# Two graph layers on 8 cores: split products taken term by term, a bias cast moved to ScalarE, new orders of work

## What was changed

`project` can take its nine matmuls term by term instead of slice by slice, and calls a function ahead of the second and third term. q and k, f and h use it: they wait for the high halves before the first term, and for a low half ahead of the term that reads it. v and gate are as before. The high half of the gate's bias rows is cast by ScalarE instead of VectorE. All four lists of steps are new, with new banks for TensorE's steps, and two "keep" more.

```diff
-            def project(dst, left, right, begun=False):
-                for kt in range(KT):
-                    for n, (a, b) in enumerate(THREE):
-                        last = te.matmul(dst, left(a, kt), right(b, kt), start=(kt + n == 0 and not begun),
-                                         stop=(kt == KT - 1 and n == 2))
+            def project(dst, left, right, begun=False, halves=None):
+                if halves is None:
+                    order = [(kt, n) for kt in range(KT) for n in range(3)]
+                else:
+                    order = [(kt, n) for n in range(3) for kt in range(KT)]
+                for i, (kt, n) in enumerate(order):
+                    a, b = THREE[n]
+                    if halves is not None and kt == 0 and n > 0:
+                        halves(n)
+                    last = te.matmul(dst, left(a, kt), right(b, kt), start=(i == 0 and not begun),
+                                     stop=(i == len(order) - 1))
                 return last
...
# qk
-                    if not_seen(s_xlo[t], GROUP):
-                        te.wait_ge(s_xlo[t], GROUP)
+                    if not_seen(s_xhi, GROUP * (t + 1)):
+                        te.wait_ge(s_xhi, GROUP * (t + 1))
                     if t == 0:
-                        if not_seen(s_wlo, i + 1):
-                            te.wait_ge(s_wlo, i + 1)
+                        if not_seen(s_whi, i + 1):
+                            te.wait_ge(s_whi, i + 1)
+                    def low_halves(n):
+                        if n == 1:
+                            if not_seen(s_xlo[t], GROUP):
+                                te.wait_ge(s_xlo[t], GROUP)
+                        elif t == 0:
+                            if not_seen(s_wlo, i + 1):
+                                te.wait_ge(s_wlo, i + 1)
...
# f (h alike, with s_x1hi and s_x1lo)
-                    if not_seen(s_clo, k + 1):
-                        te.wait_ge(s_clo, k + 1)
+                    if not_seen(s_chi, k + 1):
+                        te.wait_ge(s_chi, k + 1)
+                    def low_half(n):
+                        if n == 2:
+                            if not_seen(s_clo, k + 1):
+                                te.wait_ge(s_clo, k + 1)
...
# ScalarE
+                elif name == "gate_hi":
+                    if not_seen(s_gb, 16):
+                        act.wait_ge(s_gb, 16)
+                    act.activation(gate_rows[:], gate_bias, ACT.Copy).then_inc(s_ghi, 1)
...
# VectorE
                 elif name == "gate_rows":
-                    if not_seen(s_gb, 16):
-                        dve.wait_ge(s_gb, 16)
-                    dve.tensor_copy(gate_rows[:], gate_bias).then_inc(s_ghi, 1)
...
# orders: ScalarE, start
-        ("xhi", 0), ("whi", 0), ("xhi", 1), ("whi", 1), ("qkout", 0), ("whi", 2), ("whi", 3), ("whi", 4),
-        ("qkout", 1), ("whi", 5), ("qkout", 2), ("xhi", 2), ("qkout", 3), ("xhi", 3), ("qkout", 4), ("neg", 0),
+        ("xhi", 0), ("xhi", 1), ("whi", 0), ("whi", 1), ("whi", 2), ("whi", 3), ("qkout", 0), ("whi", 4), ("whi", 5),
+        ("qkout", 1), ("qkout", 2), ("qkout", 3), ("xhi", 2), ("qkout", 4), ("qkout", 5), ("xhi", 3), ("neg", 0),
# orders: VectorE, start
-        ("wlo", 0), ("xlo", 0), ("xlo", 1), ("wlo", 1), ("wlo", 2), ("wlo", 3), ("wlo", 4), ("wlo", 5), ("mask", 0),
+        ("xlo", 0), ("wlo", 0), ("xlo", 1), ("wlo", 1), ("wlo", 2), ("wlo", 3), ("wlo", 4), ("wlo", 5), ("mask", 0),
# orders: GpSimd, end
-        ("rstd0", 7), ("prod", 6), ("ex", 3), ("rows", 5), ("hq", 5), ("qwlo", 6), ("prod", 7), ("rows", 6),
-        ("rstd1", 2), ("ex", 4), ("qwlo", 7), ("hq", 6), ("rows", 7), ("hq", 7), ("ex", 5), ("rstd1", 3),
-        ("rstd1", 4), ("rstd1", 5), ("rstd1", 6), ("rstd1", 7),
+        ("ex", 3), ("hq", 5), ("rows", 5), ("rstd1", 1), ("qwlo", 6), ("prod", 7), ("rows", 6), ("hq", 6), ("ex", 4),
+        ("qwlo", 7), ("rstd1", 2), ("rows", 7), ("hq", 7), ("ex", 5), ("rstd1", 3), ("rstd1", 4), ("rstd1", 5),
+        ("rstd1", 6), ("rstd1", 7),
...
```

More of the change, by code:

```diff
@@ L71 @@
         ("keep", 1, 7), ("keep", 2, 7), ("qk", 0, 0), ("qk", 1, 1), ("keep", 3, 7), ("keep", 4, 7), ("keep", 5, 7),
[18 rows of a table removed]
-        ("gate", 6, 0), ("sumsT", 6, 5), ("pv1", 7, 3), ("keep", 10, 6), ("keep", 11, 6), ("keep", 12, 6),
-        ("keep", 13, 6), ("sumsT", 7, 3), ("gate", 7, 1),
[17 rows of a table added]
+        ("sumsT", 4, 6), ("pv1", 5, 1), ("wb", 6, 3, 4, 5), ("sumsT", 5, 1), ("keep", 11, 0), ("qwT", 7, 0),
+        ("pv1", 6, 3), ("wb", 7, 4, 5, 6), ("gate", 6, 0), ("sumsT", 6, 3), ("pv1", 7, 5), ("keep", 12, 1),
@@ L92 @@
+        ("keep", 13, 1), ("keep", 14, 1), ("keep", 15, 1), ("sumsT", 7, 5), ("gate", 7, 2),
     ],
     "ACT": [
-        ("xhi", 0), ("whi", 0), ("xhi", 1), ("whi", 1), ("qkout", 0), ("whi", 2), ("whi", 3), ("whi", 4),
-        ("qkout", 1), ("whi", 5), ("qkout", 2), ("xhi", 2), ("qkout", 3), ("xhi", 3), ("qkout", 4), ("neg", 0),
-        ("qkout", 5), ("whi", 6), ("qkout", 6), ("exp", 0), ("qkout", 7), ("qkout", 8), ("qkout", 9), ("xhi", 4),
-        ("qkout", 10), ("qkout", 11), ("whi", 7), ("pTo", 0), ("pTo", 1), ("xhi", 5), ("neg", 1), ("whi", 8),
@@ new lines @@
+        ("qkout", 1), ("qkout", 2), ("qkout", 3), ("xhi", 2), ("qkout", 4), ("qkout", 5), ("xhi", 3), ("neg", 0),
+        ("whi", 6), ("qkout", 6), ("exp", 0), ("qkout", 7), ("qkout", 8), ("exp", 1), ("neg", 1), ("pTo", 0),
+        ("qkout", 9), ("qkout", 10), ("qkout", 11), ("xhi", 4), ("xhi", 5), ("pTo", 1), ("whi", 7), ("gate_hi", 0),
+        ("whi", 8), ("chi", 0), ("exp", 2), ("pTo", 2), ("xhi", 6), ("exp", 3), ("pTo", 3), ("whi", 9), ("qkout", 12),
+        ("qkout", 13), ("pTo", 4), ("qkout", 14), ("qkout", 15), ("qkout", 16), ("pTo", 5), ("qkout", 17), ("chi", 1),
@@ new lines @@
+        ("xhi", 7), ("chi", 2), ("x1", 0), ("x1hi", 0), ("qkout", 18), ("hout", 0), ("x1", 1), ("exp", 4),
+        ("x1hi", 1), ("pTo", 6), ("qkout", 19), ("qkout", 20), ("qrw", 0), ("qkout", 21), ("hout", 1), ("exp", 5),
+        ("x1", 2), ("qwTo", 0), ("pTo", 7), ("qkout", 22), ("pTo", 8), ("x1hi", 2), ("qrw", 1), ("pTo", 9),
+        ("qkout", 23), ("chi", 3), ("gatet", 0), ("chi", 4), ("qwTo", 1), ("hout", 2), ("sumsTo", 0), ("exp", 6),
+        ("qrw", 2), ("pTo", 10), ("qwTo", 2), ("x1", 3), ("pTo", 11), ("sumsTo", 1), ("chi", 5), ("exp", 7),
@@ new lines @@
+        ("elu", 0), ("x1", 4), ("x1hi", 3), ("elu", 1), ("x1hi", 4), ("pTo", 12), ("gatet", 1), ("hout", 3),
+        ("pTo", 13), ("pTo", 14), ("pTo", 15), ("qrw", 3), ("hout", 4), ("sumsTo", 2), ("chi", 6), ("x1", 5),
+        ("chi", 7), ("qwTo", 3), ("elu", 2), ("gatet", 2), ("x1hi", 5), ("qrw", 4), ("hout", 5), ("x1", 6),
+        ("qwTo", 4), ("x1hi", 6), ("qrw", 5), ("gatet", 3), ("sumsTo", 3), ("x1", 7), ("hout", 6), ("elu", 3),
+        ("x1hi", 7), ("out", 0), ("qwTo", 5), ("gatet", 4), ("qrw", 6), ("hout", 7), ("sumsTo", 4), ("qwTo", 6),
@@ L113 @@
+        ("elu", 4), ("sumsTo", 5), ("qrw", 7), ("qwTo", 7), ("out", 1), ("out", 2), ("elu", 5), ("sumsTo", 6),
+        ("gatet", 5), ("sumsTo", 7), ("elu", 6), ("out", 3), ("gatet", 6), ("out", 4), ("elu", 7), ("gatet", 7),
+        ("out", 5), ("out", 6),
     ],
     "DVE": [
-        ("wlo", 0), ("xlo", 0), ("xlo", 1), ("wlo", 1), ("wlo", 2), ("wlo", 3), ("wlo", 4), ("wlo", 5), ("mask", 0),
-        ("max", 0), ("wlo", 6), ("rden0", 0), ("mask", 1), ("max", 1), ("gate_rows", 0), ("vout", 0), ("mask", 2),
@@ L117 @@
[L117 to L121, removed]
@@ L122 @@
-        ("e", 0), ("clo", 3), ("rden0", 5), ("mask", 6), ("max", 6), ("mask", 7), ("clo", 4), ("hb", 2), ("max", 7),
[4 rows of a table removed]
-        ("sum1", 1), ("ds", 3), ("rden1", 2), ("cap", 3), ("f_raw", 2), ("clo", 6), ("ds", 4), ("clo", 7), ("cap", 4),
[9 rows of a table removed]
+        ("xlo", 0), ("wlo", 0), ("xlo", 1), ("wlo", 1), ("wlo", 2), ("wlo", 3), ("wlo", 4), ("wlo", 5), ("mask", 0),
+        ("max", 0), ("wlo", 6), ("mask", 1), ("rden0", 0), ("max", 1), ("vout", 0), ("rden0", 1), ("wabs", 0),
+        ("vout", 1), ("mask", 2), ("max", 2), ("wlo", 7), ("clo", 0), ("mask", 3), ("wlo", 8), ("rden0", 2),
@@ new lines @@
+        ("vout", 2), ("max", 3), ("sum0", 0), ("rden0", 3), ("vout", 3), ("stats0", 0), ("wlo", 9), ("mv0", 0),
+        ("clo", 1), ("x1lo", 0), ("mask", 4), ("sum0", 1), ("clo", 2), ("mask", 5), ("stats0", 1), ("max", 4),
+        ("mv0", 1), ("sum0", 2), ("max", 5), ("stats0", 2), ("hb", 0), ("gate_rows", 0), ("rden0", 4), ("ds", 0),
+        ("x1lo", 1), ("cap", 0), ("hb", 1), ("mv0", 2), ("vout", 4), ("vout", 5), ("ds", 1), ("cap", 1), ("rden0", 5),
+        ("x1lo", 2), ("e", 0), ("mask", 6), ("max", 6), ("clo", 3), ("clo", 4), ("hb", 2), ("mask", 7), ("sum0", 3),
[14 rows of a table added]
@@ L137 @@
     ],
     "POOL": [
-        ("heads", 0), ("xlo", 2), ("xlo", 3), ("norm", 0), ("xlo", 4), ("x_res", 0), ("xlo", 5), ("clip", 0),
```

(40 more changed lines are left out.)

## The computation

```python
# x: (64, 128, 384) f32, adj: (64, 128, 128) bool
def layer0(x):                      # 6 heads of 64
    q, k, v = heads(x @ Wq + bq), heads(x @ Wk + bk), heads(x @ Wv + bv)
    probs = softmax(q @ k.T / 8 + where(adj, 0, NEG))
    return merge(probs @ v) @ Wf + bf
def layer1(x):                      # 12 heads of 32
    h = einsum('bnd,ade->bane', x, W)
    th = tanh(h)
    attn = th @ w_src + (th @ w_dst).T
    attn = softmax(where(adj, leaky(attn, 0.2), -999))
    feat = elu(merge(attn @ h + b))
    gate = sigmoid(x @ H_w.T + H_b)
    return gate * feat + (1 - gate) * x
x = layernorm(x + layer0(x))
x = layernorm(x + layer1(x))
```

## Baseline

| what | before |
|---|---|
| time, median of 2 runs | 146.71 us (146.61 to 146.82) |
| the profiled execution's own time | 146.55 us |
| its span on the page | 143.6 us |
| spans of the 8 cores | 142.9 to 144.0 us |
| granted TensorE clock, mean per core | 0.961 to 0.969 |
| TensorE matmul busy | 131.7 us (92%) |
| VectorE / ScalarE / GpSimd busy | 98.0 / 90.3 / 79.7 us |
| DMA queue, share of 16 engines | 21.0% |

### Its profile

How to read it: one execution, slowest core, us unless ns; L and a number is a source line. 1 busy time by engine, 2 the same in 40 slices (tenths; PEclk the granted TensorE clock), 3 DMA queues, 4 the chain that set the end, 5 groups by cost and what they waited for, 6 DMA issues and landing times.

```text
span 143.6 us, 3983 instructions; the slowest of 8 cores (142.9 to 144.0 us)
## 1 busy us (share of the span) xinstructions
PE 131.7 (92%) x1282; PEld 122.0 (85%) x1282; DVE 98.0 (68%) x185; ACT 90.3 (63%) x268; POOL 79.7 (55%) x115
## 2 busy tenths in 40 slices
PE   4999999999999999999999999999999998589900
PEld 4999999999999899999898989889998886469800
DVE  2235056909954599515799439778699989999991
ACT  4537909789869708797556494648717485662751
POOL 5301301860465977185686474682769787986221
PEclk9999888889999999999999999999999999999996
DMA  4899998910000000000000000000001000110122
GB/s 116 208 303 305 287 351 299 307 53 2 0 0 0 5 0 0 2 5 0 0 5 0 2 5 0 2 5 0 0 0 47 14 7 0 55 55 6 55 110 110
DMA packets 4195, 9.76 MB, mean 68 GB/s; under 512 B 464, under 2 KB 2256, under 8 KB 4176
## 3 DMA queue, kind: packets, MB, share of 16 engines
q1 hardware_dynamic: 4176, 9.52, 21.0%
HBM read 7.95 MB, written 1.57 MB: 66 GB/s over the span
## 4 chain that ended last, share of the span: by engine, by line
PE 89%; issue 3%; DVE 2%; POOL 2%; ACT 1%; POOLq 0%; DVEq 0%; ACTq 0%
PE banks L488 55%; PE banks L534 5%; PE banks L544 4%; PE banks L557 4%; PE banks L632 4%; PE banks L498 4%; PE banks L637 3%; PE banks L502 2%; PE banks L646 2%; PE banks L618 2%; PE banks L576 2%; PE banks L608 1%; PE banks L599 1%; POOL h L1153 1%; POOL exp_less_x L1187 1%
## 5 line engine op out<-in xcount | busy, mean ns | idle before, releaser
L1133 POOL TENSOR_TENSOR probs<-probs,rden 128x768 f32<-128x768 f32 x8 | 11.8, 1470 | 20.0 <-DVE rden L909 20.0
L710 ACT ACTIVATE probs<-masked,neg_max 128x128 f32<-128x128 f32 x48 | 18.6, 391 | 5.3 <-DVE neg_max L902 3.9
L1144 POOL TENSOR_TENSOR prod<-th,const 128x768 f32<-128x768 f32 x8 | 15.1, 1882 | 2.7 <-ACT th L753 2.3
L488 PE MATMUL banks<-xT,w_q 128*128 128x256 f32 x108 | 15.7, 292 | 0.0
L891 DVE TENSOR_TENSOR masked<-banks,neg 128x768 f32<-128x768 f32 x8 | 7.6, 953 | 11.1 <-PE banks L534 11.1
L488 PE MATMUL banks<-xT,w_k 128*128 128x256 f32 x108 | 15.2, 287 | 0.0
L488 PE MATMUL banks<-w_v,xT 128*128 128x384 f32 x72 | 14.8, 353 | 0.0
L488 PEld LDWEIGHTS banks<-xT,w_q 128*128 128x128 f32 x108 | 14.1, 196 | 0.5 <-issue 0.2
L488 PE MATMUL banks<-w_h,x1T 128*128 128x384 f32 x72 | 14.4, 344 | 0.0
L1080 POOL TENSOR_TENSOR rstd<-mv,minus_half 128x1 f32<-128x1 f32 x16 | 8.8, 551 | 9.9 <-DVE mv L1051 5.5
L488 PEld LDWEIGHTS banks<-xT,w_k 128*128 128x128 f32 x108 | 14.1, 196 | 0.0
(11 more groups left out here) (113 smaller groups left out, 315.6 us busy)
## 6 DMA issues: line engine op xcount, KB each, us to landing
x_res<-xn SPq DMA_DIRECT2D x4, 384.0 KB, 12.5
y<-x_res SPq DMA_DIRECT2D x8, 192.0 KB, 1.9
x_in<-xt SPq DMA_DIRECT2D x3, 384.0 KB, 8.2
w_stage<-wts SPq DMA_DIRECT2D x2, 576.0 KB, 7.9
weights<-wts SPq DMA_DIRECT2D x2, 576.0 KB, 12.6
weights<-wqk SPq DMA_DIRECT2D x2, 384.0 KB, 7.0
const<-cst SPq DMA_DIRECT2D x1, 592.0 KB, 10.9
x_in<-xt SPq DMA_DIRECT2D x1, 387.0 KB, 3.5
```

The lines of the kernel that those rows point to most:

```text
L488: last = te.matmul(dst, left(a, kt), right(b, kt), start=(kt + n == 0 and not begun), stop=(kt == KT - 1 and n == 2))
L710: last = act.activation(probs0[:, k % 2, b, j * P:(j + 1) * P], masked[:, k % 2, n, :], ACT.Exp, bias=neg_max[:, k % 2, n:n + 1], accum_ou ...
L1133: pool.tensor_tensor(probs, probs, per_head(rden0[:], P), ALU.mult).then_inc(s_norm, 1)
L1144: pool.tensor_tensor(prod[:, :, :, 0:HD1], th[:].rearrange("p (h e) -> p h e", h=H1).unsqueeze(1).broadcast_to([P, 2, H1, HD1]), w_ds.rear ...
```

## On the chip

New time over old: 0.9858, so faster.

The changed kernel takes 144.78 us (144.56 to 145.06, 7 runs), the kernel before 146.76 us beside it; the ratio is 0.9858, 95% interval 0.9833 to 0.9884. That is 1.98 us, 1.4%, less.

The account below looks back on a forecast made before the run. TensorE was taken to bound the kernel, with VectorE just as full late; 1.6 us at the start plus 0.5 us at the end, less 0.1 us for stalls, gave 144.7 us, range 142.7 to 146.9 us.

Parts of the forecast that it names:

- the start: First stage: high-by-high products go first and four weight pieces are cast ahead of the first output; 1.6 us gained.
- the end: Near the weighted sum of graph 6: GpSimd multiply put ahead of the subtraction, about 0.8 us, of which perhaps 0.5 us counts.
- less 0.1 us: Whole kernel: deduction of 0.1 us from the gain for the new order's own stalls.
- The moved bias cast: Gate's bias rows: about 0.3 us taken off VectorE, which was said to have slack there; worth nothing.
- The split waits of f and h: Products of f and h: later waits for low halves, on a TensorE said not to idle there; worth nothing.
- The rival: Middle: new order leaves TensorE some 3 us of small waits, lower clock stretches on, 148 us; slower by over 2%: 0.05.

## Review

### Why the predicted time was right, and its sum was not

The forecast was 144.7 us, and the change measured 144.78 us against 146.76 us. The sum behind it was 1.6 us at the start plus 0.5 us at the end less 0.1 us. Measured were about 0.55 us at the start, nothing that lasts at the end, and 1.06 us in a place for which the sum had no term, so the near hit is a coincidence.

**The main cause, half of it: a microsecond behind the last instruction.** The profiled execution's time less its longest span (the time from a core's first to its last instruction) fell from 2.55 to 1.49 us. With 40 long-met waits put at the end of TensorE's program alone, where that engine idles, the difference fell from 2.59 us in the mean to 1.53 us, the spans stayed, and executions in which no core's clock fell took 145.49 us in place of 146.54 us. The traces show the mechanism's outside: a 16 KB load of an instruction queue, 1.9 to 2.2 us behind the span on four of the eight cores before, and inside the span on all eight, at 133 to 135 us after the change and at 135 to 136 us with the 40 waits. The changed TensorE program is 36 instructions longer, by its added waits and two fillers. That the load holds up the program's end is inferred from the load's place moving together with the time. The Trainium skill, on the page Runtime: NRT & Kernel Launch, section Instruction fetch mechanics, says that code is refilled in blocks of 16 KiB and that the cost of crossing one is mostly hidden; the block size agrees with the 0.16 MB in 10 packets here, while the cost seems hidden here only where the load falls inside the span. The reverse was not shown: the changed kernel with its split undone, 26 instructions shorter and 10 longer than before, kept 1.5 us in three of four executions, so how long the program must be is open.

**The other half, inside the spans: in the compared traces, the lead of the start.** The spans fell by 0.70 us in the mean of the cores. The first projection led by 0.55 us, the gate product of graph 5 by 0.56 us and the last gate product by 0.69 us. This is read from one trace of each kernel, and no run gave back the start alone under this clock, so it is not shown by experiment. The granted clock, 0.81 for some 15 us in both kernels, is not the reason: on four cores that stretch was as long after as before, 15.2 us, and their spans fell by 0.72 us in the mean, against 0.68 us on the four where it became 1.2 to 2.2 us shorter.

**At full clock the same gain comes from another place: what VectorE does ahead of the reading of the first v product.** "The moved bias cast is about 0.3 us off a VectorE that has slack there: nothing" is not contradicted by the compared traces, but it fails here. VectorE had slack as a share of the stretch, but its list had the gate's bias rows ahead of a read that frees a PSUM bank. In the other sets of runs, on cores at full clock, the cast took 0.96 us and the subtraction behind it 2.00 us, and TensorE waited 1.8 us near 29 us for that bank, which its third v product shares with the first in the lists of before. With only the first entries of ScalarE's and VectorE's lists changed and the 40 waits the kernel took 145.55 us, with the 40 waits alone 145.49 us. With the bias rows also moved, it took 144.61 us against 146.98 us of before, and the mean span fell from 143.63 to 142.51 us, though in its trace the start had no lead. The 1.1 us inside the span and the microsecond behind it are together about what the whole change gains.

**In the compared traces this wait is not there.** The granted clock was 0.81 for some 15 us in both kernels, beginning between 15 and 23 us. Before the change, on the core of the profile, a GpSimd addition that at full clock stood beside the subtraction came later, the bias rows took VectorE 0.35 and 1.33 us, it had read the first v product by 29.01 us, and TensorE, at the lower clock, came to the third one only at 29.72 us:

```profile
27.09 1.33 DVE L846 TENSOR_TENSOR gate_rows<-exp_less_x,gate_rows 64x384 fp32r<-64x384 f32 x1
...
28.45 0.56 DVE L879 TENSOR_TENSOR v<-banks,bias_v 128x384 f32<-128x384 f32 x1
...
29.72 2.04 PE L488 MATMUL banks<-w_v,xT 128*128 128x384 f32 x9
```

No core waits there. What moving the bias rows is worth under that clock was not run. In the changed kernel the third v product has another bank and comes only after 32 us, so there the moved cast is not the only thing that can spare the wait.

**The start: right direction, wrong size.** 1.6 us was forecast for it, and 0.55 us came in the mean of the cores (0.93 us for the first projection and 1.06 us for the third on the core of the profile). Two readings failed. The forecast took the room from one core, whose first projection at 8.71 us was the latest of the eight; their mean was 7.96 us. And it said that the third projection began at 12.07 us because its weights were cast late. The fillers ahead of it ran until 12.11 us, and the low half of its weights was there by 11.92 us, so it began right behind the fillers. After the change it did so again: they ran until 11.0 us, and the products began at 11.01 us, though the weights' low half had been made by 9.40 us.

**The end: right order, no gain.** 0.5 us was forecast for the multiply that now runs ahead of the subtraction. The wait of 0.41 us for it is gone, and the weighted sum of graph 6 started 1.08 us earlier. But TensorE was 0.80 us ahead at the weighted sum before it, and 0.85 us ahead at the gate product behind it, since the next product then waited 0.16 us for a GpSimd step. A kernel with the old order at the end, the one with the bias rows moved, gained as much.

**The split waits of f and h, nothing: right with the old lists,** and those of q and k too. Added to the kernel of before at equal program length, the split products took 146.21 us where the unsplit took 146.22 us. With the new lists, undoing the split left 144.92 us, which is not separated from the 144.78 us of the change.

**The rival,** 3 us of new small waits in the middle under a low clock, 148 us, did not come: the new lists show no wait of TensorE over 0.2 us between 12 and 118 us on the profiled core.

### What to carry to other kernels

Compare the time with the longest span before looking for a gain inside it: here half of 2 us lay behind the last instruction, and 40 empty waits in an idle tail had the same effect. Read the room for a gain from all cores, not from the slowest one: the latest start was 8.71 us, the mean 7.96 us. In a list-ordered kernel, look for entries that stand ahead of a read which frees a bank; an engine with a third of its time free can still hold up the one that bounds, here for 1.8 us. Such a wait can be missing from the trace at hand, as it was where the clock dipped, so look at cores of other executions too. And an equal wait in two traces says that it took nothing from what was won ahead of it.

### What the runs showed of the hardware

- One subtraction of 64x384 on VectorE, both inputs in SBUF, took 2.00 us beside a GpSimd addition of 1.94 us that had started 0.4 us earlier, and ended 0.4 us behind it; moved to 59.8 us the same subtraction took 0.56 us. The cast of the same rows took 0.96 us on VectorE where it began beside a GpSimd subtraction, 0.35 us where it did not (kernel before, 26.64 us), and 0.51 us on ScalarE. From the tile's view, first with the 40 waits alone, then with the bias rows moved:

```profile
L848 DVE TENSOR_TENSOR gate_rows<-exp_less_x,gate_rows x1: 1996/1996/1996, 26.4 to 26.4; 64x384 fp32r<-64x384 f32 x1
```

```profile
L852 DVE TENSOR_TENSOR gate_rows<-exp_less_x,gate_rows x1: 558/558/558, 59.8 to 59.8; 64x384 fp32r<-64x384 f32 x1
```

  The Trainium skill, on the page SBUF — State Buffer, section Who interferes with whom, has a VectorE instruction with two SBUF inputs wait for a GpSimd one that reads SBUF and came first; by that rule, the trace agrees, as the 2.00 us are nearly what was left of the addition (1.57 us) and the 0.56 us together.

- The same kernels did not always get the same granted clock: 0.81 for 14.7 to 16.9 us on all cores of the first two traces, no dip on most cores of the later runs, which were on other chips or at other times, and 3.4 us at 0.5 on a few, with spans of 144.7 to 144.9 us in the mean where the others had 143.3 to 143.4 us.
